# Graph attention with residual layer norm on eight cores: other orders at the start, the pair changes and the last slot

### What does this kernel compute?

```python
def layer(x, spatial_encoding, edge_encoding, Wq, Wk, Wv, Wout):   # x 2048x256, both encodings adj 2048x2048
    n, d = x.shape
    h = Wq.shape[1] // d                                           # 8 heads of 256
    q = (x @ Wq).reshape(h, n, d)
    k = (x @ Wk).reshape(h, n, d)
    v = (x @ Wv).reshape(h, n, d)
    a = jnp.einsum('hnd,hmd->hnm', q, k) * d ** (-0.5)
    a = a + spatial_encoding + edge_encoding
    mask = spatial_encoding == 0.0
    a = jax.nn.softmax(jnp.where(mask, -1000000.0, a), axis=-1)
    a = jnp.where(mask, 0.0, a)
    out = jnp.einsum('hnm,hmd->hnd', a, v)
    return out.transpose(1, 0, 2).reshape(n, h * d) @ Wout
out = _layernorm(x + layer(x, adj, adj, Wq, Wk, Wv, Wout), axis=-1)
```

### Which lines change?

Four things. On the queue, Wk's second block is asked for ahead of x instead of behind it; TensorE makes both blocks of M's first chunk before the first query product (which is then made high part first, with the low part after), and the second query block comes before M's second chunk. ScalarE takes over the high cut of Wq from VectorE, and M's first chunk is cut by block, not by half block. At a pair change ScalarE cuts both query blocks ahead of the exponentials, cuts the output and Wout between the two tiles' exponentials, and cuts xn last; GpSimd cuts Wout before its second sum and xn after it; VectorE cuts the output before the first probability tile, and the second tile after both bias additions. In the last slots VectorE takes one sum from GpSimd, turns the sums and makes the weights earlier, and its head additions and z cuts stand elsewhere.

```diff
@@ queue
         load_wk(1)
+        load_wk(2)
         for e in range(T):
             load_first_xt(e)
-        load_wk(2)
@@ TensorE
         warm_up()
-        stage_first_block()
-        stage_first_q()
-        stage_second_block()
+        stage_first_m(0)
+        stage_first_m(1)
+        stage_first_q_high()
+        stage_q_low(0, 0)
+        stage_q(0, 1)
         stage_m(1)
-        stage_q(0, 1)
@@ ScalarE, start
         cut_wk(0)
+        cut_wq(0)
         cut_wk(1)
-        cut_first_xt(0)
-        cut_first_block(0)
-        cut_first_block(1)
-        cut_first_xt(1)
+        cut_wq(1)
         cut_wk(2)
+        cut_first_m(0)
+        for e in range(T):
+            cut_first_xt(e)
+        cut_first_m(1)
         cut_wk(3)
         cut_q(0, 0)
-        cut_second_block()
         cut_wk(4)
+        cut_q(0, 1)
         cut_m(1)
-        cut_q(0, 1)
@@ ScalarE, pair change
                 cut_q(g, 0)
+                cut_q(g, 1)
                 high_p(i, 0)
                 exps(i, 0)
-                cut_q(g, 1)
-                cut_xn(p - 1)
+                cut_o(p - 2)
+                cut_wo(p - 2, 1)
                 high_p(i, 1)
                 exps(i, 1)
-                cut_o(p - 2)
-                cut_wo(p - 2, 1)
                 make_weights(p - 2)
+                cut_xn(p - 1)
@@ ScalarE, last slot
-        cut_z(BY_DVE, 0)
         high_p(BY_DVE, 1)
         exps(BY_DVE, 1)
+        cut_z(BY_DVE, 0)
@@ GpSimd
             sum_probs(i, 0)
             if c == 0:
+                cut_wo(p - 2, 1)
+            if g < ITEMS - 1:
+                sum_probs(i, 1)
+            if c == 0:
                 cut_xn(p - 1)
-            sum_probs(i, 1)
-            if c == 0:
-                cut_wo(p - 2, 1)
@@ VectorE, pair change
             cut_q(g, 1)
-            cut_p(i, 0)
             if c == 0:
                 cut_o(p - 2)
-            cut_p(i, 1)
+            cut_p(i, 0)
+            if c:
+                cut_p(i, 1)
...
                 add_bias(g, 1)
+                cut_p(i, 1)
                 add_head(p - 2, 0)
@@ VectorE, last slots
         cut_q(g, 0)
-        join_sums(LAST - 1)
+        join_sums(LAST - 1, 0)
+        sum_probs(i, 1)
+        join_sums(LAST - 1, 1)
+        turn_sums(LAST - 1)
         cut_q(g, 1)
...
         gather_sums(LAST - 1)
+        invert_sums(LAST - 1)
+        make_weights(LAST - 1)
         cut_z(i, 1)
...
+        cut_p(BY_DVE, 1)
         cut_z(BY_DVE, 0)
-        cut_p(BY_DVE, 1)
-        invert_sums(LAST - 1)
-        make_weights(LAST - 1)
         for i in range(BY_DVE + 1, ITEMS):
+            if i == BY_DVE + 1:
+                add_head(LAST - 1, 0)
             cut_p(i, 0)
             if i == BY_DVE + 1:
-                for h in range(2):
-                    add_head(LAST - 1, h)
+                add_head(LAST - 1, 1)
```

### What does the profiler show before the change?

The page is one execution under the profiler, slowest core; times in us unless marked ns, Lnnn a source line. Parts: engine busy times, 40 slices in busy tenths (PEclk is TensorE's granted clock), DMA queues, the critical chain, the costliest instruction groups (busy, mean ns, idle before and its releaser), DMA issues.

```text
span 394.4 us, 5749 instructions; the slowest of 8 cores (391.5 to 394.4 us)
## 1 busy us (share of the span) xinstructions
PE 382.2 (97%) x1728; PEld 315.9 (80%) x1728; DVE 275.1 (70%) x364; ACT 163.8 (42%) x191; POOL 191.2 (48%) x115
## 2 busy tenths in 40 slices
PE   6999999999999999899999999999999999999994
PEld 6888888888888888688888888788888888878883
DVE  2679777789687488854647288773737568898764
ACT  3543442364433423544251713717061614667621
POOL 0377853459544515865361804957081722248410
PEclk9899999999999999999999999999999999999998
DMA  7676300010000001100000001110000000100000
GB/s 193 209 217 187 103 0 2 0 53 2 0 2 0 0 2 54 54 28 27 2 0 1 2 0 56 35 47 28 0 2 0 0 2 0 29 0 29 0 0 29
DMA packets 5213, 13.74 MB, mean 35 GB/s; under 512 B 576, under 2 KB 1344, under 8 KB 5184
## 3 DMA queue, kind: packets, MB, share of 16 engines
q1 hardware_dynamic: 4896, 13.11, 10.7%
q10 hardware_dynamic: 288, 0.26, 0.2%
HBM read 13.11 MB, written 0.26 MB: 34 GB/s over the span
## 4 chain that ended last, share of the span: by engine, by line
PE 79%; DVE 6%; issue 5%; POOL 4%; ACT 2%; DMA 2%; DVEq 0%; SPq 0%; ACTq 0%; POOLq 0%
PE ps_o L523 19%; PE ps_ring L494 18%; PE ps_ring L468 18%; PE ps_ring L446 12%; PE ps_ring L458 6%; PE ps_ring L360 2%; DMA staging<-x_first 2%; DVE keymax L1177 1%; DVE logits L1161 1%; POOL logits L998 1%; POOL z_lo L962 1%; PE ps_ring L426 1%; POOL xa_lo L958 1%; PE ps_o L587 1%; ACT p_hi L796 1%
## 5 line engine op out<-in xcount | busy, mean ns | idle before, releaser
L998 POOL TENSOR_TENSOR logits<-logits,maxes 128x1024 f32<-128x1024 f32 x23 | 54.8, 2407 | 83.2 <-DVE keymax L1177 55.8
L811 ACT ACTIVATE z_hi<-ps_ring 128x1024 fp32r<-128x1024 f32 (+1 forms) x35 | 29.2, 854 | 107.9 <-PE ps_ring L494 107.9
L1145 DVE TENSOR_TENSOR qk_lo<-ps_ring,qk_hi 128x1024 fp32r<-128x1024 f32 (+1 forms) x33 | 34.5, 1058 | 47.6 <-ACT qk_hi L780 47.6
L1245 DVE TENSOR_TENSOR z_lo<-ps_ring,z_hi 128x1024 fp32r<-128x1024 f32 (+1 forms) x35 | 34.7, 1007 | 19.7 <-ACT z_hi L811 19.6
L1237 DVE TENSOR_TENSOR p_lo<-logits,p_hi 128x1024 fp32r<-128x1024 f32 x32 | 45.2, 1436 | 4.2 <-ACT logits L801 4.2
L780 ACT ACTIVATE qk_hi<-ps_ring 128x1024 fp32r<-128x1024 f32 (+1 forms) x33 | 28.9, 890 | 37.4 <-PE ps_ring L458 35.7
L1161 DVE TENSOR_TENSOR logits<-ps_ring,bias 128x1024 f32<-128x1024 f32 (+1 forms) x39 | 39.3, 1027 | 7.1 <-PE ps_ring L468 7.0
L796 ACT ACTIVATE p_hi<-logits 128x1024 fp32r<-128x1024 f32 x32 | 33.8, 1056 | 19.8 <-POOL logits L998 10.6
L1177 DVE TENSOR_TENSOR keymax<-keymax,logits 128x512 f32<-128x512 f32 x48 | 35.8, 746 | 6.8 <-DVE logits L1161 4.0
L494 PE MATMUL ps_ring<-p_hi,xa_hi 128*128 128x512 f32 x128 | 39.6, 390 | 0.0
L494 PE MATMUL ps_ring<-p_hi,xa_lo 128*128 128x512 f32 x128 | 39.5, 390 | 0.0
(11 more groups left out here) (186 smaller groups left out, 713.0 us busy)
## 6 DMA issues: line engine op xcount, KB each, us to landing
bias<-adj_t SPq DMA_DIRECT2D x4, 512.0 KB, 8.7
wo_raw<-wout SPq DMA_DIRECT2D x8, 256.0 KB, 3.0
logits<-wv SPq DMA_DIRECT2D x4, 512.0 KB, 4.1
staging<-x_n SPq DMA_DIRECT2D x4, 512.0 KB, 3.7
logits<-wk_t SPq DMA_DIRECT2D x3, 512.0 KB, 9.3
staging<-x_t SPq DMA_DIRECT2D x3, 512.0 KB, 3.3
staging<-x_first SPq DMA_DIRECT2D x2, 256.0 KB, 6.7
logits<-wk_first SPq DMA_DIRECT2D x2, 128.0 KB, 3.4
```

Source lines behind the costliest of these rows:

```text
L998: pool.tensor_tensor(tile, tile, maxes[:, h, :].unsqueeze(1).to_broadcast([P, WIDE // R, R]), ALU.subtract).then_inc(shifted, 1)
L1145: done = dve.tensor_tensor(lo, ps[:, banks, :].rearrange("p t (h r) -> p t h r", h=2), hi, ALU.subtract)
L1245: done = dve.tensor_tensor(lo, ps[:, banks, :].rearrange("p t (k r) -> p t k r", k=2), hi, ALU.subtract)
```

### What were the times without the change?

| what | value |
|---|---|
| time, median of 3 runs | 394.49 us (394.48 to 394.84) |
| profiled execution's own time | 396.2 us |
| span of its slowest core (core 7) | 394.4 us |
| spans of the other cores | 391.5 to 392.3 us |
| granted TensorE clock, core 7 / others | 0.993 / 0.995 to 0.999 |
| TensorE busy | 382.2 us (97%) |
| VectorE busy | 275.1 us (70%) |
| GpSimd busy | 191.2 us (48%) |
| ScalarE busy | 163.8 us (42%) |

### What was predicted before the run?

TensorE, 97% busy, was taken to bound the kernel. Pair changes 2.0, last slot 0.8 and start 1.2 us summed to 4.0 us, giving 390.3 us, from 388.0 to 392.6; chance of faster 0.86.

### What happened to the run time?

The edit saved 0.84% of the run time.

The changed kernel takes 391.59 us (median), the kernel before 394.66 us beside it: the ratio is 0.9916, 95% interval 0.9900 to 0.9932, so about 3.3 us less. Executions in which one die ran long at a lower granted clock are left out of every ratio and every comparison of cores here, though some medians and ranges still hold them.

A forecast was written before the change was run, and what follows sets the result against it.

The forecast's parts named there:

- Pair changes: At the two pair changes: closing TensorE's holes gives 1.3 us each, less 0.3 us each for xn; 2.0 us in all.
- two holes: TensorE's waits at each pair change, for ScalarE's query cut and GpSimd's Wout cut; about 0.65 us each, both should close.
- The fear for xn: At each pair change: xn, cut last, comes about 4.7 us later, just when Wout products would end; 0.3 us left for it.
- Last slot: In the last slot: the accumulator's wait and some thinner issue around it should go; 0.8 us faster.
- the accumulator's wait: In the last slot: TensorE's 0.5 us wait should go, since weights and one head addition are moved earlier.
- Start: At the start: both blocks of M first fill part of TensorE's 1.8 us hole, x lands 0.9 us later; 1.2 us gain.
- the other side: Slower case: xn cut stretches, x late; each pair change loses 0.7 us, start 1.5, last slot gains nothing: 396.6 us.

### Why was the prediction right in its time and wrong in its terms?

The main cause of the measured 3.3 us is the new order at the two pair changes. With that part alone the kernel took 391.3 us against 394.8, ratio 0.9911 (0.9889 to 0.9932), as much as the whole change; with everything but that part, the time from the first z product behind the first pair change to the one behind the second was 91.83 us, exactly as before, where the changed kernel takes 90.2 us. Each pair change became about 1.65 us shorter on every core, of which some 0.3 us at the first one came along with the new start. On core 0 of the kernel before TensorE lost 1.8 us at each change in three waits (0.73 us for the query cut, 0.32 us for VectorE's low half of the output, 0.73 us for the Wout cut); in the changed kernel 0.2 us is left, for xn. The shown mechanism has two parts: the output and Wout cuts no longer stand behind xn, and GpSimd's cuts and sums no longer stand still beside VectorE's subtractions of two SBUF tiles (its Wout cut took 1.30 us instead of 2.29, its second sum 1.38 instead of 2.29). Where the two still meet, GpSimd is now first and VectorE pays: its probability cuts took 1.80 and 2.16 us instead of 1.2.

*Pair changes, forecast 2.0 us, measured 3.0 with their orders alone and 3.3 in the whole change.* Forecast was that two holes of 0.65 us each close at a change, less 0.3 us for a late xn. The term was too small: the two holes cost 0.73 us each, the third wait of 0.32 us for the output cut was left out, and xn cost 0.2 us. The mechanism was also incomplete. The holes were taken as independent, each worth its own length. They are not: cutting the second query block early, alone, made the kernel 0.3% slower (1.0032, 1.0020 to 1.0044), because ScalarE's cut of 1.0 us moved ahead of the exponentials on which GpSimd's chain hangs. Without the early cut the other orders gave 1.05 us per change, with it 1.4 to 1.6 us. And VectorE's order, of which the forecast said nothing, was worth 0.85 us per change: with ScalarE's and GpSimd's orders alone, GpSimd's sum beside VectorE's subtraction took 2.29 us instead of 1.29, and TensorE waited 1.1 us for xn. The fear for xn was justified in kind: xn comes 4 us later, z waits for it, and the wait is short only because that overlap was also taken out.

On this clash the Trainium skill ("SBUF — State Buffer", Who interferes with whom, and its Summary: rules for kernel authors) says that a VectorE instruction with two SBUF inputs contends with a GpSimd instruction that reads SBUF, that the second to start is blocked until the first has finished, and that outside its two-port modes VectorE does not contend with at most one SBUF input. The trace agrees: GpSimd's sum took 2.28 us beside a subtraction of two SBUF tiles and 1.29 us beside one that reads PSUM and one SBUF tile, and VectorE took 3.33 us instead of 1.2 where GpSimd had started 0.16 us ahead.

*Last slot (from z behind the second pair change to z behind the last pair's first o product), forecast 0.8 us faster, measured 0.5 us slower.* The step that failed is that the accumulator's wait "should go, since weights and one head addition are moved earlier", priced without what stood behind the weights. The wait did go: the part behind the Wout products became 0.96 us shorter (12.52 to 11.56 us on core 0). But inverting the sums and making the weights now stood ahead of the z cut, the shift, the bias addition and the maxima that release TensorE's transposes. They put that cut 1.6 us behind its ScalarE half, most of it one tiny instruction that took 1.59 us while GpSimd was cutting xn, and the part ahead of the Wout products grew 1.4 us. With only the inversion and the weights moved to where VectorE had been idle, the kernel took 390.29 us, ratio to before 0.9889 (0.9868 to 0.9911), and the last slot was 0.64 us shorter than before: the forecast 0.8 us was nearly there to be had, in another place of the list.

*Start, forecast 1.2 us, measured about 0.1 on an ordinary core.* The step that failed is the size: TensorE's 1.8 us of idling for the first query product, and the 4.58 us of its twelve products, were read on the slowest core alone. The other seven idled 0.5 to 1.4 us there, and core 0 ran the twelve products in 2.96 us at the full granted clock; those cores had little to gain. In the traces, five kernels with the old start have slowest cores whose scores start at 27.2 to 30.2 us, three with the new one at 27.2 to 27.7 us. Over the executions whose core spans are on record, the slowest core was longer than the median core by 1.1 us on average with the old start (63 executions, 0.1 to 4.6 us) and by 0.6 us with the new one (9 executions, 0.2 to 1.1 us). That the new start spares the worst core, by some 0.5 us of a run's time, is therefore suggested, not shown; what the whole start is worth in the time of a run was not measured with an interval.

*The sum.* 390.3 us was forecast and 391.59 measured, within 388.0 to 392.6: an undersized gain at the pair changes (3.0 to 3.3 for 2.0), and two gains that did not come (the last slot +0.5 for -0.8, the start -0.1 on the median core for -1.2). The direction was right for its main reason; the closeness is partly luck. The sum of the other side does not come out: with nothing gained in the last slot, 394.5 + 2 x 0.7 + 1.5 us is 397.4 us and not 396.6.

### What carries over to other kernels?

Two waits of one engine that hang on one chain are not worth the sum of their lengths: follow the chain behind the instruction that is moved, look at what moves back when it comes forward, and look for waits too short for a list of waits in the starts of the engine's own instructions. When VectorE works from two SBUF tiles beside GpSimd, the order of the two lists decides which of them stands still, so a reordering is priced with the long and the short duration of each instruction, both of which the trace already holds. Read a start on all cores before a gain is taken from the slowest, and put small preparatory work where its engine waits in the trace, not merely earlier.

### What did the runs show of the hardware that was not expected?

- An instruction on 128x4 elements took 1.59 us on VectorE beside GpSimd's subtraction of 128x1024, on all eight cores of the changed kernel, 0.52 us beside the end of a sum of 128x512 in the kernel before, and 0.16 us where GpSimd was idle; both times it ended within 0.02 us of GpSimd's instruction on core 0.
- TensorE's granted clock fell at the start on two of the 64 cores in the traces, each time behind 1.8 us without a product. Core 7 of the kernel before had 0.72 granted between 8 and 14 us and issued at half its usual pace for part of it (products of 512 columns each 0.43 us instead of 0.23); with the early query cut alone, core 7 idled 1.8 us for ScalarE's cut of Wk and then had 0.64 between 16 and 20 us. That is the 1.2 GHz level for part of the stretch and the 2.4 GHz level for the rest. Idling alone does not decide it: with the pair-change orders but without the early query cut, core 5 idled 2.2 us for the first query product and had 1.00 between 8 and 16 us, like core 0 of the kernel before, which idled 0.5 us.
- The transpose that spreads the maxima at the first pair change began 0.53 to 0.55 us after its release on every core of every kernel with the old start, and 0.17 us after it with the new one; at the second pair change it was 0.17 us in all of them. The 0.3 us by which the new start shortens the time from the first score product to z behind the first pair change goes with it: with the old pair-change orders TensorE's hole ahead of the scores shrank by 0.39 us on core 0 (0.65 to 0.26), and with the new ones z's wait for xn by 0.28 us (0.42 to 0.14). Why the gap changes with the start was not found.
